# An LSTM inside an attention and FFN kernel: the output gate taken apart for the last 32 steps, four bank pairs for the FFN, h's rounding dealt out in another order

### What is the reference?

```python
x = x + attention(cond(x))                       # x is x1T in the kernel
a = x[:, t] @ Wx + b + prev_h @ Wh               # per step t, four gates of 128
i, f, o = sigmoid(a_i), sigmoid(a_f), sigmoid(a_o)
g = tanh(a_g)
c = f * prev_c + i * g
h = o * tanh(c)                                  # 128 steps, one after another
# FFN on all h: 128 -> 352 -> 128, everything on integer grids
xq = round(h / s_x)                              # s_x from max|h| over everything
hf = silu(xq @ q(w_gate).T) * (xq @ q(w_up).T)
hq = round(hf / s_h)                             # s_h from max|hf| over everything
x = x + (hq @ q(w_down).T) * scales
```

### What was edited?

- The gates are reordered on the host to o, i, f, g, in `Wx`, `Wh` and the bias; the reads on DVE and ACT follow.
- From step `APART` = 96 the output gate's sums lie in a bank of their own (2 or 3, by eights of steps), filled by one more bias matmul of 128 columns and by its own `fill_piece`. The products run in the order i, f, g, o; `preact` is raised by the third of the last four, a new `preact_o` by the fourth. ACT takes tanh of 48 columns, then, after a wait for `preact_o`, of 16; DVE waits for the second one (`gate_o_done`) before `o_scaled`.
- The FFN's pairs take four bank pairs by turns, (4, 6, 2, 0). Three pairs are primed ahead, the one in banks 2 and 3 after a wait for the last output gate; the others are primed in the loop. Behind the last pair, blocks 2 and 3 of the last product are primed first.
- h's rounding: ACT takes block 1, block 2 and the third chunk of block 3, DVE block 0 and the first two chunks of block 3; the last products run in the order 0, 1, 2, 3. Filler matmuls there: nine instead of seven behind the spread of the maximum, one behind the second block instead of three behind the first.
- `zeros_early(6, 1)` instead of three ahead of step 1.

```diff
+OUTPUT_FIRST = [2, 0, 1, 3]
...
-        FFN_BANK = (4, 6, 2)
+        FFN_BANKS = (4, 6, 2, 0)
+        PAIRS_AHEAD = 3
+
+        def ffn_bank(n):
+            return FFN_BANKS[n % len(FFN_BANKS)]
...
-        H_ON_ACT = ((0, slice(1, 2)), (1, ALL_K), (2, ALL_K))
-        H_ON_DVE = ((0, slice(0, 1)), (0, slice(2, 3)), (3, ALL_K))
-        H_COUNTS = {0: (1, 2), 1: (2, 0), 3: (0, 3), 2: (3, 0)}
-        DOWN_ORDER = (0, 1, 3, 2)
-
-        ZEROS_SPREAD = ((0, 4), (5, 7))
-        ZEROS_DOWN = (3, 0, 0, 0)
+        H_ON_ACT = ((1, ALL_K), (2, ALL_K), (3, slice(2, 3)))
+        H_ON_DVE = ((0, ALL_K), (3, slice(0, 2)))
+        H_COUNTS = {0: (0, 1), 1: (1, 1), 2: (2, 1), 3: (3, 2)}
+        DOWN_ORDER = (0, 1, 2, 3)
+
+        ZEROS_SPREAD = ((0, 4), (5, 9))
+        ZEROS_DOWN = (0, 1, 0, 0)
...
+        APART = 96
+        O_BANKS = (2, 3)
+
+        def o_bank(t):
+            return O_BANKS[t // BANK_STEPS % 2]
...
+                first = B if t >= APART else 0
+                A.activation(gates_sb[:, now, first:GATES * B], bank[(t // BANK_STEPS) % 2][:, slot + first:slot + GATES * B], ACT.Tanh,
                              scale=scale).then_inc(gates_done, 1)
+                if t >= APART:
+                    ac.wait_ge(preact_o, t - APART + 1)
+                    A.activation(gates_sb[:, now, 0:B], bank[o_bank(t)][:, t % BANK_STEPS * B:(t % BANK_STEPS + 1) * B], ACT.Tanh,
+                                 scale=scale).then_inc(gate_o_done, 1)
...
+            def fill_bias_o(chunk):
+                b0 = o_bank(chunk * BANK_STEPS)
+                claim(b0)
+                E.matmul(bank[b0][:, 0:BANK_STEPS * B], bias_T[:, :], gate_pick[:, 0, :].unsqueeze(1).broadcast_to(
+                    [PARTS * GATES, BANK_STEPS, B]), start=True, stop=False, skip_group_check=True)
...
-            zeros_early(3, 1)
+            zeros_early(6, 1)
...
+                def products_of(w, h, last=False):
+                    for g in (1, 2, 3, 0) if t >= APART else range(GATES):
                         col = (slot * GATES + g) * B
+                        out = bank[dst][:, col:col + B]
+                        if t >= APART and g == 0:
+                            out = bank[o_bank(t)][:, slot * B:(slot + 1) * B]
+                        ins = E.matmul(out, w[:, g * P:(g + 1) * P], h[:, part, :], start=False, stop=True, skip_group_check=True)
+                        if last and g == 3:
+                            ins.then_inc(preact, 1)
+                    if last and t >= APART:
+                        ins.then_inc(preact_o, 1)
...
                     if slot == 1:
                         fill_bias(1 - dst)
+                        if chunk * BANK_STEPS >= APART:
+                            fill_bias_o(chunk)
...
-                b0, rows = FFN_BANK[k], chunk_rows(k)
-                if c >= 1:
-                    last = [m for m in range(n) if FFN[m][1] == k][-1]
+                b0, rows = ffn_bank(n), chunk_rows(k)
+                last = n - len(FFN_BANKS)
                 for m in range(2):
-                    if c >= 1:
+                    if last >= 0:
                         if m == 0:
                             pe.wait_ge(silu_done, last + 1)
                         else:
                             pe.wait_ge(up_done if FFN[last][2] else h_done, same_kind(last) + 1)
+                    if n >= PAIRS_AHEAD:
                         less_zero(b0 + m, m, k, P, rows, True)
...
+            pe.wait_ge(silu_done, 9)
+            zeros_tail(4, ZEROS_SPREAD[1][0])
+            pe.wait_ge(up_done, same_kind(8) + 1)
+            for c in (2, 3):
+                for k in range(IC):
+                    less_zero(2 + c, 2, k, chunk_rows(k), P, k == 0)
...
+                if t >= APART:
+                    v.wait_ge(gate_o_done, t - APART + 1)
+                V.tensor_scalar(o_scaled[:, :], G[:, now, 0:B], 1.0, H_SCALE / 2, ALU.add, ALU.mult).then_inc(o_ready, 1)
```

More of the change, by code:

```diff
@@ L1356, in fill_bias @@
                     [PARTS * GATES, BANK_STEPS, GATES, B]), start=True, stop=False, skip_group_check=True)
+            def fill_bias_o(chunk):
[3 more added lines that the diff above has]
+                    [PARTS * GATES, BANK_STEPS, B]), start=True, stop=False, skip_group_check=True)
             def fill_piece(dst, chunk, g):
+                if g == 0 and chunk * BANK_STEPS >= APART:
+                    return E.matmul(bank[o_bank(chunk * BANK_STEPS)][:, 0:BANK_STEPS * B].rearrange("p (s b) -> p s b", b=B),
+                                    wx_sb[:, 0:P], x1T[:, chunk * BANK_STEPS:(chunk + 1) * BANK_STEPS, :],
+                                    start=False, stop=False, skip_group_check=True)
                 out = bank[dst][:, :].rearrange("p (s g b) -> p s g b", g=GATES, b=B)[:, :, g, :]
@@ L1454, in recur @@
                 slot, dst, part = t % BANK_STEPS, (t // BANK_STEPS) % 2, (t + 1) % 2
-                def products_of(w, h):
-                    for g in range(GATES):
+                def products_of(w, h, last=False):
+                    for g in (1, 2, 3, 0) if t >= APART else range(GATES):
                         col = (slot * GATES + g) * B
-                        ins = E.matmul(bank[dst][:, col:col + B], w[:, g * P:(g + 1) * P], h[:, part, :],
-                                       start=False, stop=True, skip_group_check=True)
-                    return ins
+                        out = bank[dst][:, col:col + B]
[6 more added lines that the diff above has]
+                        ins.then_inc(preact_o, 1)
                 pe.wait_ge(hidden_hi, t)
@@ L1465, in recur @@
                 pe.wait_ge(hidden_lo, t)
[L1466 removed]
+                products_of(wh_hi, h_lo, True)
                 chunk = t // BANK_STEPS + 1
@@ L1562, in _ @@
             pe.wait_ge(ffn_pads, 3)
-            for k in (1, 0, 2):
+            for n in range(PAIRS_AHEAD):
+                k = FFN[n][1]
+                if ffn_bank(n) in O_BANKS:
+                    pe.wait_ge(gate_o_done, S - APART)
                 for m in range(2):
-                    less_zero(FFN_BANK[k] + m, m, k, P, chunk_rows(k), True)
+                    less_zero(ffn_bank(n) + m, m, k, P, chunk_rows(k), True)
             spread_max(0)
@@ L1593, in _ @@
             pe.wait_ge(h_done, sum(not f[2] for f in FFN))
-            for k in range(IC):
-                less_zero(5, 2, k, chunk_rows(k), P, k == 0)
             spread_max(1)
@@ L1969, in _ @@
                                        op0=ALU.mult, op1=ALU.add).then_inc(cell, 1)
-                V.tensor_scalar(o_scaled[:, :], G[:, now, 2 * B:3 * B], 1.0, H_SCALE / 2, ALU.add, ALU.mult).then_inc(o_ready, 1)
+                if t >= APART:
+                    v.wait_ge(gate_o_done, t - APART + 1)
+                V.tensor_scalar(o_scaled[:, :], G[:, now, 0:B], 1.0, H_SCALE / 2, ALU.add, ALU.mult).then_inc(o_ready, 1)
                 v.wait_ge(tanh_done, t + 1)
@@ L2012, in direct @@
                 v.wait_ge(gateup, 2 * n + 2)
-                V.scalar_tensor_tensor(out=h_ffn[0:rows, k, c * QUAD:(c + 1) * QUAD], in0=bank[FFN_BANK[k] + 1][0:rows, :],
+                V.scalar_tensor_tensor(out=h_ffn[0:rows, k, c * QUAD:(c + 1) * QUAD], in0=bank[ffn_bank(n) + 1][0:rows, :],
                                        scalar=gu_scale[0:rows, 1, k:k + 1], in1=silu_direct[same_kind(n) % 2][0:rows, :],
```

18 lines of the change are left out of this document (9 added, 9 removed).

### Where does the old version spend its time?

One profiled execution on the slowest core, in us unless ns is written; L12 is line 12 of the kernel. 1 busy time (PEld: TensorE's weight loads), 2 busy tenths in 40 slices (PEclk: granted clock), 3 DMA queues, 4 the chain that ended last, 5 costly groups with the idle time before them and its releaser, 6 DMA issues.

```text
span 299.2 us, 9181 instructions
## 1 busy us (share of the span) xinstructions
PE 262.0 (88%) x3444; PEld 154.9 (52%) x3444; DVE 211.4 (71%) x1041; ACT 185.3 (62%) x585; POOL 68.9 (23%) x107
## 2 busy tenths in 40 slices
PE   7666987999999899999999999999888888888894
PEld 2344845556675566556565666554544445433341
DVE  5687888787757777776777877455665565556984
ACT  7669856757878877677546667555225324545943
POOL 5712432692021068610200011011000000000630
PEclk9979998999999999999999999999999999999999
DMA  2434101000001000000000000000000000000004
GB/s 74 147 92 117 38 0 37 3 2 2 3 3 37 2 2 4 2 0 3 2 2 3 3 2 2 2 1 3 2 0 3 0 2 0 3 0 2 0 0 140
DMA packets 7499, 5.59 MB, mean 19 GB/s; under 512 B 1697, under 2 KB 6305, under 8 KB 7457
## 3 DMA queue, kind: packets, MB, share of 16 engines
q1 hardware_dynamic: 7168, 4.89, 6.1%
q10 hardware_dynamic: 288, 0.13, 0.2%
HBM read 2.40 MB, written 1.05 MB: 12 GB/s over the span
## 4 chain that ended last, share of the span: by engine, by line
PE 45%; DVE 29%; ACT 15%; issue 6%; POOL 2%; DMA 1%; DVEq 0%; SPq 0%; POOLq 0%; ACTq 0%
PE bank L1459 17%; PE bank L1478 8%; ACT tanh_c L1098 6%; DVE prod L1965 5%; DVE gates_sb L1968 5%; DVE neg_max L1767 5%; ACT gates_sb L1093 4%; DVE h_hi L1974 4%; PE bank L1559 2%; PE bank L1301 2%; PE bank L1360 2%; PE bank L1584 2%; PE bank L1245 2%; PE bank L1355 1%; DVE h_lo L1979 1%
## 5 line engine op out<-in xcount | busy, mean ns | idle before, releaser
L1478 PE MATMUL bank<-ident_b,zero_w 128*128 128x512 bf16 x282 | 82.0, 384 | 0.0
L1093 ACT ACTIVATE gates_sb<-bank 128x64 f32<-128x64 f32 x128 | 28.7, 224 | 50.6 <-PE bank L1459 50.3
L1459 PEld LDWEIGHTS bank<-h_hi,wh_hi 128*128 128x128 f16 x508 | 21.7, 96 | 62.6 <-DVE h_hi L1974 58.8
L1098 ACT ACTIVATE tanh_c<-gates_sb 128x16 f32<-128x16 f32 x128 | 27.6, 216 | 38.9 <-DVE gates_sb L1968 36.2
L1965 DVE SCALAR_TENSOR_TENSOR prod<-gates_sb 128x32 f32<-128x32 f32 x128 | 24.7, 193 | 37.4 <-ACT gates_sb L1093 33.4
L1459 PE MATMUL bank<-h_hi,wh_hi 128*128 128x16 f16 x508 | 32.7, 172 | 17.7 <-DVE h_hi L1974 16.4
L1974 DVE TENSOR_TENSOR h_hi<-o_scaled,tanh_c 128x16 f16<-128x16 f32 x127 | 22.3, 175 | 24.7 <-ACT tanh_c L1098 24.2
L1478 PEld LDWEIGHTS bank<-ident_b,zero_w 128*128 128x128 bf16 x282 | 24.3, 98 | 18.1 <-issue 7.7
L1459 PE MATMUL bank<-h_lo,wh_hi 128*128 128x16 f16 x508 | 32.7, 172 | 0.0
L1459 PE MATMUL bank<-h_hi,wh_lo 128*128 128x16 f16 x508 | 31.0, 169 | 0.0
L867 ACT ACTIVATE probs<-bank,gain_max 128x512 f32<-128x512 f32 (+1 forms) x44 | 29.4, 676 | 2.5 <-PE bank L1254 2.1
(11 more groups left out here) (244 smaller groups left out, 472.3 us busy)
## 6 DMA issues: line engine op xcount, KB each, us to landing
xT_sb<-xT SPq DMA_DIRECT2D x4, 256.0 KB, 4.0
v_all<-v_tok SPq DMA_DIRECT2D x12, 64.0 KB, 2.1
outT<-probs SPq DMA_DIRECT2D x3, 256.0 KB, 2.5
wh_sb<-Wh SPq DMA_DIRECT2D x1, 256.0 KB, 3.7
v<-v_tok SPq DMA_DIRECT2D x8, 32.0 KB, 1.9
wx_sb<-Wx SPq DMA_DIRECT2D x1, 256.0 KB, 2.8
v<-yn_tok SPq DMA_DIRECT2D x8, 32.0 KB, 2.4
v_all<-yn_tok SPq DMA_DIRECT2D x4, 64.0 KB, 2.2
```

The costliest lines, as they stand in the source:

```text
L1093: A.activation(gates_sb[:, now, 0:GATES * B], bank[(t // BANK_STEPS) % 2][:, slot:slot + GATES * B], ACT.Tanh, scale=scale).then_inc(gates ...
L1098: A.activation(tanh_c[:, :], gates_sb[:, nxt, GATES * B:], ACT.Tanh, scale=0.5).then_inc(tanh_done, 1)
L1459: ins = E.matmul(bank[dst][:, col:col + B], w[:, g * P:(g + 1) * P], h[:, part, :], start=False, stop=True, skip_group_check=True)
L1478: E.matmul(bank[1 - ((t + 1) // BANK_STEPS) % 2][:, :], zero_w[:, :], ident_b[:, :].unsqueeze(1).broadcast_to([P, 4, P]), start=False, sto ...
```

### How fast was the old version?

| | us |
|---|---|
| median of three timed runs | 301.29 |
| lowest, highest | 300.83, 301.96 |
| the profiled execution, its own time | 300.96 |
| its span, first to last instruction | 299.2 |
| busy PE, DVE, ACT, POOL | 262.0, 211.4, 185.3, 68.9 |
| mean granted clock of PE, share of full speed | 0.988 |

### What happened to the run time?

Change in run time: -0.54%.

| | us |
|---|---|
| median of 12 runs of the changed kernel (lowest, highest) | 299.0 (298.22, 300.1) |
| median of 12 runs of the kernel before beside them | 300.71 (299.74, 301.96) |
| ratio, 95% interval | 0.9946 (0.9926 to 0.9965) |
| the profiled execution, its own time; its span | 299.23; 297.1 |
| mean granted clock of PE, share of full speed | 0.985 |

The kernel is 0.54% faster, 1.63 us by the ratio. 299.6 had been forecast, within 298.3 to 301.0.

The account below looks back on a forecast made before the run. The prediction took the length of the recurrence's serial ring, not any engine, as the bound. It summed -1.2 - 0.49 + 0.05 + 0 = -1.64 us, median 301.29 to 299.6 us, range 298.3 to 301.0.

Parts of the forecast that it names:

- Part 1: Output gate apart in the 32 steps from 96: 1.2 us off net, between 0.6 and 1.5.
- The columns: Gates' tanh on ACT reads 48 columns, not 64: 14 ns gained a step, at most 17.
- The signal: ACT signalled by the third of the last four products, not the fourth: 0.030 us gained a step.
- The bias steps: Extra 128-column bias products on PE in four steps: 0.03 to 0.36 us lost, 0.2 taken.
- the ring: Serial chain of a late step, h_hi, h_lo, products, gates' tanh, cell state, cell's tanh, next h_hi: 1.76 us, the bound.
- The second tanh: New 16-column tanh on ACT, 0.17 to 0.22 us, inside ACT's 0.47 us idle time: costs nothing.
- Part 2: Four pairs of banks in the FFN remove ACT's wait and DVE's idling: 0.49 us off, between 0.3 and 0.54.
- Part 3: h's rounding shared otherwise between ACT and DVE: costs 0.05 us, between -0.1 and +0.2.
- Part 4: Three more filler matmuls in PE's idle time ahead of step 1: 0, with 0.9 us gain as the far end.
- The rival that the clock doesn't fall at step 3: PE keeps its clock after the added fillers: another 0.7 to 0.9 us go, 298.8 us; chance 0.27.
- One of the two gains missing: Shorter tanh gains nothing and bias steps pay fully, or FFN's DVE still waits for POOL: 300.3 us; chance 0.18.
- The slow one: Added 16-column tanh delays o_scaled if ending beyond 0.70 us after the first's start: 304.0 us; chance 0.10.

Follow-up runs that it names:

- the extra filler: The changed kernel plus one 512-column filler matmul in each of the three steps past 96 with both bias products; 299.89 us, one run.
- the two copies: The changed kernel plus an unused ACT copy between each step's two tanh from step 96: 256 columns 299.66 us, 512 columns 305.07 us, one run each.
- the first kernel: The kernel before with only the output gate apart from step 96; 300.25 against 301.16 us, ratio 0.9982.
- the second: The kernel before with only the FFN's four bank pairs and the priming they ask for; 299.89 us, ratio 0.9981.

### Why was the prediction right, and where it was not?

The forecast was -1.64 us, the ratio gives -1.63. Its interval is 1.1 to 2.2 us, and two terms of the sum were off in opposite directions, so agreement to 0.01 us is luck; that the two gains are there, and by which mechanisms, is not. The stages say which terms carried it and which two cancelled.

- **Part 1, forecast -1.2: -1.19** (1.16 from 96 to 127 and 0.03 in the step before). The sum is right, the terms are not. The gain of a step was put at 0.030 + 0.014 = 0.044 us; it is 0.036 to 0.040, which makes 1.2 over 32 steps instead of 1.41. The columns were well sized where they act: by the groups by form the activation of 48 columns takes 211 ns in the mean, the one of 64 took 224, and `prod` starts 0.013 us sooner behind the tanh, though the whole step lost only 0.009 to 0.011 by it. The signal was put too high: the tanh starts 0.025 us sooner behind the products, where 0.030 had been worked out, and the step lost 0.026 to 0.028 by it. Each of these is one profile against another; the kernels that keep the old recurrence differ from each other by up to 0.002 us a step.
- **The bias steps, forecast +0.2: 0.** The loss that should have brought 1.41 down to 1.2 isn't there. The price of the product was near the low end (0.07 us in a range of 0.05 to 0.14): its weight load starts 0.01 us after the bias product and is over long before that ends. The Trainium skill, page "TensorE: Matmul & The Clock Gate", section "Part 2: What happens when you issue a matmul", has weight loads pulled ahead of running matmuls; for these two products, with 12 rows each, the trace agrees, while the change-over to the fillers, with 128 rows, shows 0.26 us of "issue" ahead of the load. The prediction said that its row shows a load that wasn't pulled ahead of a bias product; the load in the earlier trace rows waits for h_hi, and the one meant is the fillers' at 233.37. With the measured price and the 0.037 that the ring lost, the forecast's own sum still gives 0.07 - 0.08 + 0.037 = 0.03 us a step. What takes that to nothing is a step of it that failed: "0.08 us before the next products can start" was taken for all the room. The products on h_hi may be another 0.1 us late, because the ring waits for h_lo, as the extra filler showed (0.37 us for three fillers, where 0.45 to 0.65 had been expected by the same reasoning). The prediction had named h_lo as the link of the ring, and then priced lateness at the h_hi products.
- **The second tanh, forecast nothing: nothing.** It even overlaps the first, which had not been counted on: over at 0.29 us, not 0.44. It takes 178 ns in the mean; the prediction's lower bound, 210 ns less 48 columns, comes to 0.16 us and not 0.17. The point from which it costs was put at 0.70 us and lies between 0.60 and 0.62, because the 0.03 us of the signal to DVE was left out and `o_scaled` must start by 0.65, not 0.70. The price beyond it was right, one for one within what the two copies can tell (0.19 us lost between 0.60 or 0.62 and 0.81).
- **Part 2, forecast -0.49: -0.51**, by the mechanism named: ACT's gap and DVE's wait for POOL are gone, and PE's wait moved to where it had been foreseen. The wait for the last output gate costs nothing, as worked out, because it stands behind four primings; the kernel with the gate alone has it ahead of them and pays 0.31 us. The edit costed at nothing beside it, the priming of the last product moved ahead, has a small price: by the end of the stage PE has run out of matmuls, and the spread of the maximum over the partitions starts 0.31 us after DVE's maximum over all, where it started 0.22 after it behind running matmuls (PE's and DVE's timelines, after and before; the maximum after, at 286.84, stands above).

```profile
287.15 0.29 PE L1592 MATMUL bank<-ident_f,amax 128*128 128x128 f32 x1 [0.27 <-DVE amax L2097]
...
288.93 0.17 DVE L2051 TENSOR_REDUCE amax<-h_max 128x1 f32<-128x12 f32 x1
289.15 0.32 PE L1554 MATMUL bank<-ident_f,amax 128*128 128x128 f32 x1
```

  The stretch from the maximum to the rounding is 0.06 longer, so part 2 is worth about 0.45 net; whether all of the loss is PE's start was not tried.
- **Part 3, forecast +0.05: +0.04**, alone and in the whole change, by the add that was named: block 2's starts 3.96 us after the rounding (288.25 to 292.21), 3.95 had been worked out.
- **Part 4, forecast 0: 0.** The rival that the clock doesn't fall at step 3 did not come in the profile, and its ground falls as far as the idle time ahead of step 1 goes: with three fillers the clock fell there in two of four profiles (the kernel before and the one with the gate alone) and was kept in the ones with the banks and the rounding alone; with six it fell in three of seven (the changed kernel, the zero matmuls alone, the filler more in the bias steps). Its price was near: against 1.83 and 1.79 us where the clock was kept, steps 3 and 4 lose 0.62 and 0.12, 0.74 us, where 0.7 to 0.9 had been put. The Trainium skill, page "TensorE: Matmul & The Clock Gate", section "Part 1: The HAM clock gate", says of the throttled matmuls at a kernel's start that their number varies from run to run of one kernel; the runs here show the like for the falls behind it (mean clock 0.974 to 0.993 for the changed kernel).
- **The other rivals.** One of the two gains missing: refuted by the two kernels with one part each. The slow one: its mechanism is real, from 0.62 us on, and the change stays 0.33 us below it.

Against the stages stand the ratios of the parts alone, -0.54 and -0.57 us with intervals that just reach zero: together 1.1 us. By the traces the first kernel wins 1.23 + 0.03 and loses 0.31 in front of the FFN, 0.95 net, the second wins 0.53 and loses 0.07 behind it, 0.46 net: together 1.4, which the intervals allow. The runs of one kernel spread over about 2 us, and the granted clock goes some of the way with them: the changed kernel took 298.2 to 298.5 us at 0.984 to 0.993 in five runs, and 300.1 at 0.974 in two.

### What carries over to other kernels?

In a serial ring, signal the next engine after the last product that it needs first, and let what is needed later follow on its own signal: 0.026 to 0.028 us in each of 32 steps were 0.8 to 0.9 us, with no work removed. Before a loss is priced, follow the delayed instruction to the link of the ring that it feeds; the room in front of it isn't all the slack there is. A kernel with one part of a change can carry a loss of its own: compare all its stages, not only the one that the part is meant for. When two terms of a sum cancel, only the stages of the trace tell it, so compare them term by term even where the total fits.

### What did the runs show of the hardware that was not expected?

- Two activations from PSUM in a row start 0.11 us apart though they take 0.21 and 0.18 us; a copy of 512 columns (0.62 us) holds the next one back by 0.52.
- Where PE's matmuls had run out, the spread started 0.31 us behind DVE's start, where they were still running 0.22.
- The fall of PE's clock wanders. In the profiles here the lower level was granted in stretches that begin near 18 to 20, 24 to 25, 41 to 42 or 48 to 50 us, though the code up to there differs by the order of the gates and filler matmuls at most; the one at 49 us costs 0.74 us in steps 3 and 4. Filling four of PE's idle stretches ahead of it raised the mean clock of twelve runs from 0.987 to 0.993, five of the twelve at 0.999 or 1.000, and did not abolish the fall. What sets it off is left open.
